# Four consecutive rows on one partition in the loads of x, the stores of h and of the result

### Which function is being tuned?

```python
# x: (6250, 256) f32; src, dst: 106250 edges sorted by dst; edge_attr_2: (106250, 2); node_vec1: (6250, 1)
h = jnp.maximum(_layernorm(x, axis=-1), 0.0)
z2 = jnp.concatenate([h[src], h[dst]], axis=1)
e = z2 @ W1 + b1
mean_agg = seg(e) / jnp.maximum(deg, 1.0)[:, None]      # seg: segment_sum over dst
w = eig[:, 0]
s = seg(jnp.abs(w)) + EPS
wn = w / s[dst]
dir_av = seg(e * jnp.abs(wn)[:, None])
dir_dx = jnp.abs(seg(e * wn[:, None]) - h)
out = jnp.concatenate([h, mean_agg, dir_av, dir_dx], axis=1) @ W2 + b2
out = out * snorm_n
out = (out - mu) / jnp.sqrt(var + BN_EPS) * gamma + beta  # mu, var over all nodes
out = h + jax.nn.relu(out)
x = x + out
```

### Which lines change?

Inside a block of four chunks, partition p holds the four consecutive rows 4p to 4p + 3 of the block instead of the rows p, 128 + p, 256 + p and 384 + p. In HBM and in SBUF a partition's share of a block is then one run of 4 KB, where it was four runs of 1 KB; `super_rows` is used by the load of x, the store of h and the store of the result. In the last pass the transpose for chunk c takes every fourth column of the block of `y_t`, beginning at column c, so that its turned rows meet the rows that `xh` holds. The chunk of 106 rows at the end has one row a partition as before.

```diff
@@ -246,7 +246,7 @@
         def super_rows(t, s):
             n, rows = super_of(s)
-            return t[s * SUPER * P:s * SUPER * P + (n - 1) * P + rows, :].rearrange("(c p) n -> p c n", c=n)
+            return t[s * SUPER * P:s * SUPER * P + (n - 1) * P + rows, :].rearrange("(p c) n -> p c n", c=n)
@@ -624,10 +624,10 @@
                 for c in range(n):
-                    m = (s * SUPER + c) * P
+                    m = s * SUPER * P + c
                     for h in range(HALVES):
                         last = pe.transpose(bank[2 * (s % 4) + c // 2][0:rows, c % 2 * D + h * P:c % 2 * D + (h + 1) * P],
-                                            y_t[:, h, m:m + rows], ident[:, :])
+                                            y_t[:, h, m:m + n * (rows - 1) + 1:n], ident[:, :])
                 last.then_inc(y_turned, 1)
```

### What does the profiler show before the change?

How to read it: one execution, slowest core, us unless ns; L and a number is a source line. 1 busy time by engine, 2 the same in 40 slices (tenths; PEclk the granted TensorE clock), 3 DMA queues, 4 the chain that set the end, 5 groups by cost and what they waited for, 6 DMA issues and landing times.

```text
span 1161.4 us, 17923 instructions
## 1 busy us (share of the span) xinstructions
PE 806.1 (69%) x4997; PEld 622.8 (54%) x4997; DVE 682.8 (59%) x1783; ACT 207.5 (18%) x495; POOL 817.7 (70%) x853
## 2 busy tenths in 40 slices
PE   2047777877777777776777678677777777777774
PEld 1025555655555555555555566555555555555564
DVE  3878755555555555565555555555555555555565
ACT  4673011111111111111111111111111111111116
POOL 2774777777777777777777777777777777777700
PEclk9998899888888889999999988988888888899997
DMA  9963444444444454444444444445544444444306
GB/s 291 339 205 95 129 140 142 141 141 141 142 138 142 142 142 139 141 142 140 129 129 136 141 136 142 141 141 143 141 142 141 141 141 142 140 140 141 107 12 221
DMA packets 117123, 170.81 MB, mean 147 GB/s; under 512 B 16779, under 2 KB 90477, under 8 KB 117101
## 3 DMA queue, kind: packets, MB, share of 16 engines
q0 software_dynamic: 39936, 109.11, 32.1%
q1 hardware_dynamic: 75227, 60.58, 17.8%
q10 hardware_dynamic: 1938, 0.85, 0.3%
HBM read 156.84 MB, written 13.64 MB: 147 GB/s over the span
## 4 chain that ended last, share of the span: by engine, by line
POOL 28%; issue 23%; PE 18%; DMA 16%; DVE 7%; ACT 4%; DVEq 2%; SPq 0%; POOLq 0%; ACTq 0%
POOL ring L451 28%; DMA ring<-h_rows,idx 16%; PE bank L527 8%; PE bank L545 5%; PE bank L552 2%; DVEq L1013 2%; PE bank L538 2%; ACT y_t L737 1%; ACT y_t L659 1%; DVE acc L910 1%; PE bank L539 1%; DVE spread_b L925 1%; DVE stats L983 1%; DMA xh<-in_x 1%; ACT ring L693 1%
## 5 line engine op out<-in xcount | busy, mean ns | idle before, releaser
L451 POOL DMA_INDIRECT ring<-h_rows,idx x792 | 773.9, 977 | 255.4 <-issue 222.7
L527 PE MATMUL bank<-ring,sel 128*64 128x257 f32 x1608 | 248.0, 434 | 268.1 <-DMA ring<-h_rows,idx 244.8
L527 PEld LDWEIGHTS bank<-ring,sel 128*64 128x64 f32 x1608 | 110.8, 149 | 346.7 <-issue 211.4
L910 DVE TENSOR_TENSOR acc<-acc,bank 128x189 f32 x416 | 143.9, 346 | 168.0 <-issue 77.4
L705 ACT ACTIVATE grp<-bank 128x257 f32<-128x257 f32 x208 | 80.3, 386 | 817.6 <-PE bank L539 815.8
L925 DVE TENSOR_TENSOR spread_b<-spread_b,bank 128x364 f32<-128x364 f32 (+2 forms) x105 | 55.2, 526 | 221.9 <-PE bank L545 214.1
L545 PE MATMUL bank<-acc,w 128*128 128x182 f32 (+2 forms) x840 | 170.3, 362 | 0.0
L545 PEld LDWEIGHTS bank<-acc,w 128*128 128x128 f32 x840 | 162.0, 232 | 0.0
L552 PE MATMUL bank<-acc,w 128*128 128x182 f32 (+2 forms) x840 | 148.8, 321 | 1.4 <-ACT acc L723 1.4
L552 PEld LDWEIGHTS bank<-acc,w 128*128 128x128 f32 x840 | 130.9, 194 | 1.9 <-ACT acc L723 1.9
L538 PE MATMUL bank<-ident,grp 128*128 128x128 f32 x416 | 99.8, 326 | 33.3 <-DVE acc L910 33.1
(11 more groups left out here) (97 smaller groups left out, 530.0 us busy)
## 6 DMA issues: line engine op xcount, KB each, us to landing
acc<-first_sums SPq DMA_DIRECT2D x34, 819.0 KB, 5.4
ring<-h_rows,idx POOLq DMA_INDIRECT x792
xh<-in_x SPq DMA_DIRECT2D x12, 512.0 KB, 8.6
h_rows<-y_t SPq DMA_DIRECT2D x12, 512.0 KB
out<-xh SPq DMA_DIRECT2D x12, 512.0 KB
h_rows_sb<-h_rows SPq DMA_DIRECT2D x33, 182.0 KB
sn<-in_node_vec SPq DMA_DIRECT2D x33, 91.0 KB, 3.0
w<-in_L_gnn_W SPq DMA_DIRECT2D x1, 1024.0 KB
```

Of the source, the lines that this page charges most:

```text
L451: pool.indirect_dma_start(out=ring[:, q % RING * TILES + t, 0:D], out_offset=None, in_=h_dram, in_offset=bass.IndirectOffsetOnAxis(ap=idx[ ...
L527: last = pe.matmul(group_ps[q % 2][u * COLS:(u + 1) * COLS, :], sel[:, q % 2, t, :], early(g * TILES + t) if was_early else ring[:, q % RI ...
L910: dve.tensor_tensor(to, to, turned[:, :, u, 0:SEL].rearrange("p h (v n) -> p v h n", v=SUMS), ALU.add).then_inc(added, 1)
```

### How long did it take before?

| what | value |
|---|---|
| time, median of 3 | 1164.62 us |
| the profiled execution: time, span | 1163.57 us, 1161.4 us |
| mean granted TensorE clock | 0.903 of full |
| PE, DVE, ACT, POOL busy | 806.1, 682.8, 207.5, 817.7 us |
| largest part of the chain that ended last | POOL, the gathers of L451: 28% |
| first block's transposes, last pass (from to) | 1134.88 to the last block's, 1151.4 us |
| packets of all queues | 117123, 170.81 MB |

### What did the forecast say?

Stores were taken to bound the last pass, with ScalarE limiting the gain; 2 us there and 0.5 us at the front gave 1162.0 us, range 1158.8 to 1167.0.

### Faster or slower?

Change in run time: -0.27%.

The changed kernel took 1160.55 us (median of 20 runs, 1157.78 to 1165.1), the kernel before 1163.68 us (median of 20 runs, 1161.96 to 1166.44): a ratio of 0.9973, 95% interval 0.9963 to 0.9983, so 2.0 to 4.3 us less, 3.1 us by the medians.

A forecast was written before the change was run, and what follows sets the result against it.

The forecast's parts named there:

- The stores bound the last pass: Last pass: stores keep queues at DMA share 1.01 to 1.02, 330 to 343 GB/s, still draining when every engine is idle.
- The gain was to be 2 us of at most 2.5 to 3 in the last pass: Last pass: 4 KB runs speed stores until ScalarE limits them; 2.5 to 3 us at most, about two thirds counted.
- The bound: Last pass: stores can't outrun ScalarE; last full block about 2 us earlier, small store following its own issue, 2.5 to 3 us.
- The sum: Whole kernel: 2 us from the last pass and 0.5 us at the front, giving 1162.0 us.
- What a packet costs beside its bytes: Stores: a quarter of the packets remain; no row shows the cost of each, so no size was given.
- 0.5 us at the front: Kernel start: only the first load, 7.71 us to landing, is on the chain; 0.5 us may go.
- TensorE's slack takes the stride: Last-pass transposes, columns 16 bytes apart: TensorE waits 0.32 us a block for ScalarE, so slack takes a small loss.
- The way to a slower kernel: Last pass: strided weight loads double, a block takes 1.95 us instead of 1.42, TensorE sets pace; 1167.5 us; slower 0.23.

### Why was the prediction right, and where a step of it failed?

The kernel went from 1163.68 to 1160.55 us, 3.1 us less (2.0 to 4.3 by the interval); 1162.0 was predicted against 1164.62 of the first three runs, 2.6 us less. The main cause is the rate of the last pass's stores: the result leaves in runs of 4 KB at 405 GB/s, where runs of 1 KB went at about 340, at a DMA share of 1.01 and more in both. For the 6.29 MB of the twelve large blocks that is 18.5 us against 15.5. In the profiles the last pass, from ScalarE's first activation to the end, took 25.60 us instead of 28.09. With 32 unused bytes behind each 1 KB of `xh`, which cuts the runs back to 1 KB and leaves the rows of a partition, their order in HBM and the strided transposes as changed, the stores fell to about 350 GB/s, the last pass took 28.00 us and the kernel 1163.7 us, the time of before.

- **The stores bound the last pass: right, and more so than was said.** From the issue of the first store to the end, the three profiles with 1 KB runs (the kernel before, the changed one with the unused bytes, the one before with half of ScalarE's scaling left out) took 23.13, 23.02 and 23.25 us, the three with 4 KB runs (the changed kernel, the same with neighbouring columns in the transposes, the same with half of the scaling left out) 20.62, 20.69 and 20.40.
- **The gain was to be 2 us of at most 2.5 to 3 in the last pass: it was 2.5.** The bound held, but its reason only in part. The prediction had ScalarE at 1.42 us a block take over the pace from the stores, and the small last store follow its own issue. With half of ScalarE's scaling left out of the changed kernel the last pass became only 0.94 us shorter, of which 0.72 is the earlier first store, and 0.22 is all that ScalarE held up: the stores, 0.524 MB at 405 GB/s or 1.29 us a block, set the end to within that. ScalarE's 1.42 us hardly bound, and the rows suggest why: the first block comes late, its transposes taking 2.08 us at a granted clock of 0.50 where a later block's took 1.23, and the later blocks caught up with it. From the first store's issue to the end of the last addition the changed kernel took 1136.91 + 14.78 - 1136.68 = 15.0 us for eleven large blocks and the small one, about 1.3 a block. The small store still had the last large one ahead of it: it was issued at 1151.8 us, and from 1152.4 to 1155.4 the queues moved 0.51 MB, where it has 0.11.
- **The sum came near by some luck.** 2 us in the last pass and 0.5 at the front were counted; 2.5 and nothing that shows were measured, so two misses cancelled.
- **What a packet costs beside its bytes** was left open by the prediction, which had no row for it. It can now be estimated from the rates: sixteen engines at 406 GB/s take 161 ns for 4 KB, at 340 or 350 GB/s 48 or 47 ns for 1 KB; four times the short run less the long one leaves 3 fixed costs, so 9 to 10 ns for each run. The Trainium skill, "DMA: Bandwidth & Descriptors", section "Why small descriptors are slow (HBM only)", has a fixed overhead of about 3 cycles beside a cycle for 32 bytes, by which 4 KB would be 7% faster than 1 KB (an estimate: 35 cycles four times against 131). The trace agrees on the direction, but shows 16 to 19%, and the trace decides.
- **0.5 us at the front: not there.** The first block of x was at VectorE at 13.52 us before and 13.31 after, but with the load in 1 KB runs again it was there at 13.27, with 4 KB runs and other edits, all in the last pass, at 13.38 and 13.66. The first load's 0.2 us is not the runs'. The rest of the front follows ScalarE, VectorE and GpSimd's gathers, and the first gather of the long loop started between 75.8 and 76.2 us in all six profiles.
- **TensorE's slack takes the stride: right.** A strided weight load took 210 ns instead of 141, eight of them 1.04 us instead of 0.86, and TensorE's wait for ScalarE shrank from 0.32 to 0.18 us a block. With neighbouring columns put back the last pass took 25.65 us instead of 25.60. The way to a slower kernel, a weight load of twice the time that makes TensorE set the pace (1167.5 us by its own sum, just beyond the stated range of 1158.8 to 1167.0), came half true in its size: a block's transposes took 1.23 us, still under ScalarE's 1.42. The Trainium skill, "Advanced Engine Details and Errata", section "SBUF Cachelines", has a penalty where each access falls in another line of 16 bytes; the 210 ns agree with that.
- **What no run explains.** The last pass accounts for 2.5 us of the 3.1; the remaining 0.6 lies within the interval. From the first gather to the last pass the six profiles took 1055.9, 1056.7, 1057.3, 1060.0, 1060.8 and 1062.1 us, in no order of the edits (the longest with 1 KB runs, but one of the shortest is the kernel before). So the 1.4 us that the changed profile gained there can't be put down to the change.

### What carries over to other kernels?

Where a profile shows the DMA share at 1 and the queues still draining after the last engine stops, the rate inside that share is what counts, and longer runs can raise it: lay rows so that what one partition sends in one transfer is one piece in both memories, and let an engine with slack pay for the changed order. The same edit on transfers whose end the rest doesn't wait for bought nothing that shows here: from 10 to 20 us, while x is loaded, all queues together moved 397 GB/s instead of 326 at a share of 1.03 and 1.04, and with 4 KB runs left only in the store of h the kernel took the time of before. To tell which work sets a last stage, measure from its first store to the end: if that stretch stays when an engine's work is halved, as here to within 0.22 us, the stores set it.

### What did the runs show of the hardware?

Runs of 1 KB don't saturate the DMA engines in bytes though they do in time: 330 to 353 GB/s at a share of 1.01 to 1.04, against 405 GB/s at 1.01 for 4 KB. An issue is shorter as well. Here is the line of the x loads in the changed kernel (shortest/median/longest ns of an issue):

```profile
L314 SPq DMA_DIRECT2D xh<-in_x x13: 363/539/1119, 5.4 to 13.2; - x13
```

With 1 KB runs the median issue of the same 512 KB took 1368 ns in the kernel before and 1341 ns with the padded `xh`; it bought no time here. And the store of 106 rows that ends the kernel moved 28 to 31 GB/s at a share of 0.08 to 0.10, some 3 us that the change left as they were.
